# Head maxima in an attention layer: turned by TensorE, or by VectorE's 32x32 transposition

### What is the reference?

```python
q = (einsum('bnd,ed->bne', y, Wq) + bq).reshape(b, n, H, 64).transpose(0, 2, 1, 3)   # k, v alike
att = softmax(einsum('bhqd,bhkd->bhqk', q, k) / 8, axis=-1)
out = einsum('bhqk,bhkd->bhqd', att, v).transpose(0, 2, 1, 3).reshape(b, n, H * 64)
out = einsum('bne,de->bnd', out, Wo) + bo
```

### Which lines change?

VectorE writes the negated maxima as float16 into the first 16 of 32 columns of `mneg` (the rest is set to zero once) and transposes that as four blocks of 32x32. The result has, in each block of 32 partitions, 16 rows of 32 queries; four transfers for each of the two rows of `mb`, eight in place of two, bring them there. The shift is no longer added to the row: it is the per-partition bias of the exponential, after the scale of 1/8, from a tile that GpSimd fills once. TensorE's turning matmul and the reordering around it are gone.

```diff
@@ -37,8 +37,9 @@
 NORM = 2
 RING = 4
 MXH = 2 * T
+SQ = 32
 OFF = 10
-SHIFT = 8.0 * math.log(256.0)
+SHIFT = math.log(256.0)
 LOW = -3.0e38
 PQ = 2 * P
 OB = 4
@@ -53,7 +54,7 @@
 
 CREDIT, DMA_CREDIT, OB_CREDIT = 2, 16, 4
 QK_STORES = (32, 48)
-M_LOADS, SET_LOADS = 80, 128
+M_LOADS, SET_LOADS, M_STORES = 80, 128, 128
 
 
 def macaron_kernel(nc, y, wq_t, wk_t, wv_t, wo_t, bq, bk, bv, bo, w_gate, w_up, w_down, out):
@@ -98,8 +99,9 @@
         qscale = sb("qscale", [P, T * D // QB], F32)
         qinv = sb("qinv", [P, T * D // QB], F32)
 
-        mrow = sb("mrow", [T, 2, P], F16)
-        mneg = sb("mneg", [P, 2, T], F32)
+        mneg = sb("mneg", [P, 2, SQ], F16)
+        mrow = sb("mrow", [P, 2, SQ], F16)
+        shift = sb("shift", [P, 1], F32)
         mx = sb("mx", [P, 2, MXH], F32)
 
         def tiles(a, n):
@@ -233,7 +235,7 @@
         scores, exps, split_v, split_p, pv = sem("scores"), sem("exps"), sem("split_v"), sem("split_p"), sem("pv")
         diff_done, relu_done, base_done, max_done = (
             sem("diff_done"), sem("relu_done"), sem("base_done"), sem("max_done"))
-        mneg_ready, max_turned, mrow_done = sem("mneg_ready"), sem("max_turned"), sem("mrow_done")
+        mneg_clear, mneg_ready, mrow_done = sem("mneg_clear"), sem("mneg_ready"), sem("mrow_done")
         ocopy, inv_done = sem("ocopy"), sem("inv_done")
         o_summed, o_scaled, ohi_done, olo_done = sem("o_summed"), sem("o_scaled"), sem("ohi_done"), sem("olo_done")
 
@@ -246,7 +248,7 @@
         out_rows = out.rearrange("o (t p) d -> p (o t) d", p=P)
 
         AHEAD = MXH + OFF
-        TURN = (MXH - OFF + 1, 2 * MXH - OFF + 1)
+        FULL = (MXH - OFF, 2 * MXH - OFF)
         HEADS_MAX = H * MXH
 
         X_CODES = [[1, 2, 2, 2, 3, 3, 3, 3], [4 + i // 2 for i in range(PAIRS)]]
@@ -312,8 +314,9 @@
 
             def store_mrow(a):
                 for row in (0, DK):
-                    sp.dma_start(mb[row:row + 1, a, :].rearrange("o (t p) -> o t p", t=T), mrow[:, a, :]
-                                 ).then_inc(mrow_in[a], 16)
+                    dst = mb[row:row + 1, a, :].rearrange("o (t s p) -> o t s p", t=T, p=SQ)
+                    for s in range(P // SQ):
+                        sp.dma_start(dst[:, :, s, :], mrow[s * SQ:s * SQ + T, a, :]).then_inc(mrow_in[a], 16)
 
             store_qk(0, 0, slice(0, P))
             store_qk(1, 1, slice(P, 2 * P))
@@ -467,6 +470,7 @@
                 pool.wait_ge(qk_out[1][b], DMA_CREDIT + QK_STORES[1] * PAIRS // 2)
             nc.gpsimd.memset(mb[:, :, :], 0.0).then_inc(pads, 1)
             nc.gpsimd.memset(one, 1.0).then_inc(pads, 1)
+            nc.gpsimd.memset(shift[:, :], SHIFT).then_inc(pads, 1)
             pool.wait_ge(bias_added, 1)
 
             nc.gpsimd.tensor_tensor(x[:, :, :], x[:, :, :], bo_all[:, :].unsqueeze(1).broadcast_to([P, T, D]), ALU.add
@@ -677,10 +681,12 @@
             def exp(s, p):
                 g = PS * p + s
                 act.wait_ge(scores, g + 1)
+                if g == 0:
+                    act.wait_ge(pads, 3)
                 if s >= LEAD:
                     act.wait_ge(pv, CREDIT + g - RING + 1)
                 nc.scalar.activation(pf[:, s % RING, :].rearrange("p (b c) -> p b c", b=2),
-                                     ps[:, 2 * (s % 2):2 * (s % 2) + 2, :], ACT.Exp, scale=DK ** -0.5
+                                     ps[:, 2 * (s % 2):2 * (s % 2) + 2, :], ACT.Exp, scale=DK ** -0.5, bias=shift[:, 0:1]
                                      ).then_inc(exps, 1)
 
             def copy_o(u, p):
@@ -704,13 +710,11 @@
                 for j in range(0, PS, 2):
                     g = 2 * MXH * p + AHEAD + j
                     ahead = not (last and j + LEAD >= PS)
-                    if j - 1 in TURN and g <= HEADS_MAX:
-                        relu(g - 1)
                     if g < HEADS_MAX:
                         relu(g)
                     if ahead:
                         exp(j + LEAD, p)
-                    if j + 1 not in TURN and g + 1 < HEADS_MAX:
+                    if g + 1 < HEADS_MAX:
                         relu(g + 1)
                     if ahead:
                         exp(j + LEAD + 1, p)
@@ -962,14 +966,19 @@
             def row_of_max(h):
 
                 dve.wait_ge(max_done, MXH * (h + 1))
-                nc.vector.tensor_reduce(mneg[:, h % 2, :], mx[:, h % 2, :].rearrange("p (q k) -> p q k", k=2),
+                if h == 0:
+                    dve.wait_ge(mneg_clear, 1)
+                if h >= 2:
+                    dve.wait_ge(mrow_done, h - 1)
+                nc.vector.tensor_reduce(mneg[:, h % 2, 0:T], mx[:, h % 2, :].rearrange("p (q k) -> p q k", k=2),
                                         AX.X, ALU.max, negate=True).then_inc(mneg_ready, 1)
 
-            def put_row(h):
-
-                dve.wait_ge(max_turned, h + 1)
-                nc.vector.tensor_scalar(mrow[:, h % 2, :], ps[0:T, 7, 0:P], SHIFT, None, ALU.add
-                                        ).then_inc(mrow_done, 1)
+            def turn_row(h):
+
+                dve.wait_ge(mneg_ready, h + 1)
+                if h >= 2:
+                    dve.wait_ge(mrow_in[h % 2], M_STORES * (h // 2))
+                nc.vector.transpose(mrow[:, h % 2, :], mneg[:, h % 2, :]).then_inc(mrow_done, 1)
 
             def split(s, p, last=False):
                 r, n = s % RING, pool_share(s, last)
@@ -994,6 +1003,7 @@
                                                scalar=1.0 / WS, in1=v3[:, :, DK:2 * DK], op0=ALU.mult,
                                                op1=ALU.subtract).then_inc(vlo_done, 1)
 
+            nc.vector.memset(mneg[:, :, :], 0.0).then_inc(mneg_clear, 1)
             for t in range(T):
                 if t:
                     pair_max(2 * t - 1)
@@ -1002,7 +1012,7 @@
             pair_max(MXH - 1)
             row_of_max(0)
             v_low(T - 1)
-            put_row(0)
+            turn_row(0)
             for g in range(MXH, AHEAD - 1):
                 pair_max(g)
             for s in range(VLEAD):
@@ -1012,18 +1022,15 @@
                 last = p == PAIRS - 1
                 for j in range(PS):
                     g = 2 * MXH * p + AHEAD + j - 1
-                    turn = j in TURN and not (last and j == TURN[1])
-                    if turn:
-                        row_of_max(2 * p + TURN.index(j) + 1)
-                    else:
-                        if j - 1 in TURN and g <= HEADS_MAX:
-                            pair_max(g - 1)
-                        if g < HEADS_MAX:
-                            pair_max(g)
+                    full = j in FULL and not (last and j == FULL[1])
+                    if g < HEADS_MAX:
+                        pair_max(g)
+                    if full:
+                        row_of_max(2 * p + FULL.index(j) + 1)
                     if not (last and j + VLEAD >= PS):
                         split(j + VLEAD, p, last)
-                    if turn:
-                        put_row(2 * p + TURN.index(j) + 1)
+                    if full:
+                        turn_row(2 * p + FULL.index(j) + 1)
                     if j % STEPS == NORM - 1 and (p or j >= STEPS):
                         invert(2 * UNITS * p + j // STEPS - 1)
             invert(2 * UNITS * PAIRS - 1)
@@ -1216,16 +1223,9 @@
                 h, n = g // MXH, g % MXH
                 if g:
                     pe.wait_ge(max_done, g)
-                if n == 0 and h:
-                    pe.wait_ge(mrow_done, h)
                 nc.tensor.matmul(ps[:, 7, :], mq[DK:P, h % 2, n // 2 * P:(n // 2 + 1) * P],
                                  mk[DK:P, h % 2, n % 2 * QW:(n % 2 + 1) * QW], start=True, stop=True
                                  ).then_inc(base_done, 1)
-
-            def turn_max(h):
-                pe.wait_ge(mneg_ready, h + 1)
-                nc.tensor.matmul(ps[0:T, 7, 0:P], mneg[:, h % 2, :], ident[:, :], start=True, stop=True
-                                 ).then_inc(max_turned, 1)
 
             pe.wait_ge(k0_done, PAIRS)
             pe.wait_ge(dk_done, PAIRS)
@@ -1253,7 +1253,7 @@
                 if s % HS == 0:
                     n = p + s // PS + 1
                     pe.wait_ge(set_in[a], SET_LOADS * n)
-                    pe.wait_ge(mrow_in[a], 32 * n)
+                    pe.wait_ge(mrow_in[a], M_STORES * n)
                 if s >= 2:
                     pe.wait_ge(exps, g - 1)
                 q = slice(b * QW, (b + 1) * QW)
@@ -1293,7 +1293,6 @@
                 if i == 1:
                     last.then_inc(pv, 1)
 
-            turn_max(0)
             diff(MXH)
             for g in range(MXH + 1, AHEAD):
                 if g == MXH + OFF // 2:
@@ -1306,8 +1305,6 @@
                 last = p == PAIRS - 1
                 for j in range(0, PS, 2):
                     ahead = not (last and j + LEAD >= PS)
-                    turn = j + 1 in TURN and not (last and j + 1 == TURN[1])
-                    late = j - 1 in TURN
```

(17 more changed lines are left out.)

### Where does the old version spend its time?

The page is one execution under the profiler, slowest core; times in us unless marked ns, Lnnn a source line. Parts: engine busy times, 40 slices in busy tenths (PEclk is TensorE's granted clock), DMA queues, the critical chain, the costliest instruction groups (busy, mean ns, idle before and its releaser), DMA issues.

```text
span 1258.6 us, 35213 instructions
## 1 busy us (share of the span) xinstructions
PE 1131.2 (90%) x13979; PEld 698.3 (55%) x13979; DVE 1119.8 (89%) x2062; ACT 982.0 (78%) x1308; POOL 757.6 (60%) x885
## 2 busy tenths in 40 slices
PE   1578677699999999999999999999999999998776
PEld 0354222266666666666666666666666666667654
DVE  6887987599999999999999999999999999884786
ACT  2446776598898989898898989888898989667743
POOL 4740021057766777677767776777667776993541
PEclk9899989799999999999999999999999999999987
DMA  4002966705051414415050522315051412000000
GB/s 120 1 1 85 324 259 219 193 2 111 3 111 27 86 26 87 96 18 111 3 111 2 111 63 50 78 35 111 2 111 27 86 43 45 3 2 2 2 13 22
DMA packets 65636, 88.10 MB, mean 70 GB/s; under 512 B 39040, under 2 KB 48192, under 8 KB 65472
## 3 DMA queue, kind: packets, MB, share of 16 engines
q1 hardware_dynamic: 65472, 85.84, 27.8%
HBM read 58.36 MB, written 27.33 MB: 68 GB/s over the span
## 4 chain that ended last, share of the span: by engine, by line
PE 75%; DVE 9%; ACT 6%; POOL 4%; issue 4%; DMA 2%; SPq 0%; ACTq 0%; POOLq 0%; DVEq 0%
PE ps L1266 26%; PE ps L1287 20%; PE ps L1211 11%; PE ps L1291 9%; PE ps L1135 2%; POOL arena L484 1%; ACT arena L665 1%; PE ps L1239 1%; PE ps L1110 1%; DMA dk_lo<-arena 1%; DVE arena L800 1%; DVE arena L992 1%; DVE arena L834 1%; PE ps L1363 1%; ACT arena L572 1%
## 5 line engine op out<-in xcount | busy, mean ns | idle before, releaser
L977 DVE TENSOR_TENSOR arena<-arena 128x768 f16<-128x768 f32 (+1 forms) x512 | 570.8, 1117 | 12.5 <-ACT arena L682 12.5
L682 ACT ACTIVATE arena<-ps 128x1024 f32<-128x1024 f32 x512 | 522.5, 1027 | 43.6 <-PE ps L1266 36.7
L484 POOL TENSOR_TENSOR arena<-arena 128x256 f16<-128x256 f32 (+1 forms) x512 | 345.1, 676 | 294.1 <-ACT arena L682 294.1
L1287 PEld LDWEIGHTS ps<-arena 128*128 128x128 bf16 x4096 | 358.5, 97 | 113.8 <-issue 73.1
L1266 PE MATMUL ps<-arena 64*128 64x512 f16 x3328 | 408.4, 378 | 0.0
L1287 PE MATMUL ps<-arena 128*128 128x129 f16 x4096 | 399.3, 222 | 3.8 <-POOL arena L484 3.3
L958 DVE CUSTOM_DVE_ANT_0 arena<-ps,arena 128x512 f32<-128x512 f32 x512 | 351.8, 687 | 54.3 <-PE ps L1221 49.8
L1291 PE MATMUL ps<-arena 128*128 128x65 f16 x4096 | 388.8, 193 | 0.0
L665 ACT ACTIVATE arena<-ps 128x512 f32<-128x512 f32 x512 | 305.1, 596 | 79.5 <-PE ps L1211 74.9
L1291 PEld LDWEIGHTS ps<-arena 128*128 128x128 f16 x4096 | 362.7, 98 | 0.0
L1266 PEld LDWEIGHTS ps<-arena 64*128 64x128 f16 x3328 | 164.6, 95 | 163.2 <-issue 2.8
(11 more groups left out here) (131 smaller groups left out, 1002.4 us busy)
## 6 DMA issues: line engine op xcount, KB each, us to landing
arena<-q_hi SPq DMA_DIRECT2D x64, 256.0 KB, 5.1
v_all<-arena SPq DMA_DIRECT2D x16, 516.0 KB, 2.7
arena<-v_all SPq DMA_DIRECT2D x16, 516.0 KB, 9.7
arena<-dk_hi SPq DMA_DIRECT2D x32, 256.0 KB, 4.1
arena<-q_lo SPq DMA_DIRECT2D x32, 256.0 KB, 6.1
arena<-dk_lo SPq DMA_DIRECT2D x32, 256.0 KB, 6.8
q_hi<-arena SPq DMA_DIRECT2D x8, 512.0 KB, 2.6
q_lo<-arena SPq DMA_DIRECT2D x8, 512.0 KB, 2.6
```

What stands on the lines that cost most here:

```text
L484: nc.gpsimd.tensor_tensor(pl[:, r, 0:n], pf[:, r, 0:n], pf[:, r, 0:n].bitcast(BF16)[:, 1::2], ALU.subtract).then_inc(split_p, 1)
L682: nc.scalar.activation(pf[:, s % RING, :].rearrange("p (b c) -> p b c", b=2), ps[:, 2 * (s % 2):2 * (s % 2) + 2, :], ACT.Exp, scale=DK ** -0.5
L977: nc.vector.tensor_tensor(pl[:, r, n:2 * QW], pf[:, r, n:2 * QW], pf[:, r, n:2 * QW].bitcast(BF16)[:, 1::2], ALU.subtract).then_inc(split_ ...
L1287: nc.tensor.matmul(o, pf[:, r, cols].bitcast(BF16)[:, 1::2], vt, start=(k == 0 and i == 0 and q % 2 == 0), stop=False, skip_group_check=True)
```

### How long did it take before?

| | |
|---|---|
| median of 3 runs | 1260.61 us (1256.11 to 1260.93) |
| profiled execution, its span | 1260.4 us, 1258.6 us |
| busy: TensorE, VectorE, ScalarE, GpSimd | 1131.2, 1119.8, 982.0, 757.6 us |
| granted TensorE clock, mean | 0.97 |
| steps of attention | from about 236 to 1142 us of the span |
| turning matmul L1227 | 32 instructions, median 282 ns each |
| VectorE reduction L965 | 173 ns |
| VectorE row with shift L971 | 16 of them, median 271 ns |
| transfer of `mrow` L315 | 32, median 571 ns to issue, 1.7 us to landing |

### Faster or slower?

New time over old: 0.9912, so faster.

The kernel after takes 1246.60 us (median of 4, 1245.70 to 1247.49), the kernel before, with its runs beside these, 1258.36 us (1255.77 to 1260.93): a ratio of 0.9912, 95% interval 0.9892 to 0.9931. The profiled execution took 1245.7 us, with a span of 1243.5 us.

What follows compares the result with a forecast made beforehand. TensorE, busy 199.54 of 200 us in attention, was taken to set the pace. From 1260.6 us, less 17.4 for turns, plus 1.5 for VectorE and 1.0 for the start, came 1245.7; predicted 1246 us, range 1240 to 1253.

Steps and rivals of the forecast that it cites:

- The main cause: Attention's turns: each costs 1.16 us through two float32 matmuls and a reordering; with both removed, all units take about 13.8 us.
- TensorE's time counts in full: Attention, 300 to 500 us: TensorE, busy 199.54 of 200 us, sets the pace; VectorE's additions count beyond a small slack.
- The number of turns: Within attention's steps: 15 turns at 1.16 us each, so 17.4 us go.
- VectorE's price: At each turn: transposition of 0.1 to 0.2 us and reduction behind the last maximum; 0.1 us a turn, 1.5 us allowed.
- The start: Before attention's first score: issuing 8 transfers takes 4.9 us instead of 1.23 for 2, costing about 1 us, once.
- The strongest way to the other side: Later heads: transfers landing after 16 instead of 7 us, about 2 us wait each, 1276 us; slower overall given 0.04.
- a start of 1260.6 us: Whole kernel before: the time from which the forecast's gains and costs were counted, 1260.6 us.

### Why was the prediction right?

**The outcome.** 1246 us was predicted, 1246.6 measured, from 1258.4 before. The main cause is what was named: a turn, where the finished maxima of one head are made into a row, no longer costs TensorE, the engine that sets the pace, anything. Two units of eight steps at a turn lasted 14.03 + 14.75 us and last 13.81 + 13.80 us; the stretch from the first unit's end to the last fell from 880.9 to 864.6 us. One run divides the 1.16 us of a turn (14.03 + 14.75 less twice 13.81). With only the old order of the maxima put back into the kernel after, it took 1255.83 us, and two units 13.59 + 14.75 us, 0.72 us more than after; the old float32 matmul makes up the other 0.44 us (14.03 less 13.59), and in the trace of before it parts two matmuls that otherwise start 0.09 us apart by 0.51 us. So the larger part of the gain isn't the matmul that was removed but the order that it forced: three of the matmuls that make the maxima's pieces (`diff`, each with its `base`) in one pair of steps, where a diff has to wait for ScalarE's `relu` to empty the one bank.

**How the cost was read.** The claim was that TensorE's time counts in full, since it was busy 199.5 of 200 us. One float32 matmul put back alone into the kernel after, in a place where nothing waits for its result, cost 0.64 us a turn for 0.39 us of instructions, and the kernel took 1252.53 us; some 0.2 us of the 0.64 came from parting a diff and a base that otherwise run together (0.64 less the 0.44 of the old place; no run changes the place alone). The page alone would have given 16 turns of two matmuls of 0.28 us, 9 us. The distance between equal events (the copies that end the units) gave the whole cost, waits included, and was the better guide.

**The number of turns was off by one.** Fifteen were counted, at 1.16 us. The last turn has no maxima behind it to be pushed together. ScalarE's copies that end the units around it, before and then after:

```profile
1064.81 0.60 ACT L692 ACTIVATE arena<-ps 128x516 f32<-128x516 f32 x1
1078.82 0.60 ACT L692 ACTIVATE arena<-ps 128x516 f32<-128x516 f32 x1 [0.86 <-PE ps L1291]
1091.11 0.60 ACT L692 ACTIVATE arena<-ps 128x516 f32<-128x516 f32 x1 [0.43 <-PE ps L1291]
```

```profile
1050.56 0.60 ACT L698 ACTIVATE arena<-ps 128x516 f32<-128x516 f32 x1
1064.49 0.60 ACT L698 ACTIVATE arena<-ps 128x516 f32<-128x516 f32 x1 [0.60 <-PE ps L1291]
1076.86 0.60 ACT L698 ACTIVATE arena<-ps 128x516 f32<-128x516 f32 x1 [0.25 <-PE ps L1291]
```

The two units take 14.01 + 12.29 us before and 13.93 + 12.37 us after, the same 26.30 us. 14 x 1.16 = 16.2 us is the term, not 17.4. That the matmul's 0.44 us isn't gained there either has another reason, which no run isolates: with the old order and no matmul the two units took 13.59 + 12.37 = 25.96 us, so there the new order is 0.34 us longer than the old one.

**VectorE's price was nought.** 1.5 us were allowed, 0.1 us a turn, for the transposition (estimated at 0.1 to 0.2 us, measured 0.20) and the reduction that now stands directly behind the last maximum. In the trace the reduction starts 0.03 us after the accumulator's reading, and the units don't grow. With one more transposition of 0.20 us at each turn they stayed at 13.81 us and the kernel took 1243.60 us; with two additions there, which took 1.35 us together and pushed the work behind them back by 1.2 us, the unit grew by 0.85 us and the kernel took 1254.15 us. So some 0.35 us of delay a turn are absorbed, and the change stays within that. This slack doesn't show as idle time: VectorE is busy for 198.30 of 200 us with and without the added transposition. It lies in VectorE's splits of the exponential, which wait for GpSimd: they take 0.95 us with no GpSimd instruction beside them and up to 1.39 us otherwise. Behind the added transposition the next split took 1.21 instead of 1.30 us, and the maximum after it came no later.

**The start cost less than allowed.** 1 us was allowed for eight transfers in place of two ahead of attention's first score. Issuing them took 5.02 us instead of 1.23, and TensorE waited 0.43 us. From the first reduction of maxima to the first score it was 7.57 us before and 7.95 us after, so 0.4 us. The rest of what the first unit's end came later (2.4 us in these two traces) lies ahead of the reduction (1.0 us) or goes with TensorE's clock, as far as these figures tell: between 230 and 262 us it was granted at 0.66 of full speed, against 0.76 before.

**The strongest way to the other side didn't come about.** The small transfers were feared to land 16 us after their turn and to hold up each head. They landed after 1.7 us, 3.2 at most, and no later head waited, with nearly 14 us between a turn and the head's first score.

**What was not foreseen: the exponential.** With its bias from a tile it takes 1115 ns instead of 1027, 37 us more of ScalarE in all. It cost next to nothing: without the bias the steps took 864.2 us in place of 864.6, with the units that have maxima at 13.81 us either way, and the last four units, which have none, at 12.74 instead of 12.83 us. The Trainium skill, ScalarE: Activation LUTs, "What ACT_TABLE_LOAD costs", states that each pointer operand of an activation adds about 93 ns; the trace agrees, with 91 ns between the medians of 1025 and 1116.

**Where a part of the hit is luck.** The prediction took 14.9 us off a start of 1260.6 us. In the traces the steps lost 16.3 us: 16.2 by fourteen turns, 0.5 by the one unit of before that had stalled, less 0.4 for the longer exponential in the last four units. Outside the steps the trace after is 1.2 us longer, 0.4 of it the start, and so the spans differ by 15.1. Too many turns (1.2 us) and the exponential left out (0.4) were offset by what was allowed too much for VectorE (1.5) and the start (0.6). The medians, though, differ by only 11.8. The median of more runs of the kernel before is 1258.4 (1257.8 and 1258.9 beside the later runs): with the right start the same terms would have given 1243.5 us, and a start 2 us too high hides 3 us of gain that the medians don't show.

These 3 us are looked for outside the steps, since three more traces with TensorE's work as in the kernel after gave 864.2 to 864.8 us for the steps; of the kernel before there is only one trace, so that its steps are as constant is assumed. With the bias left out the kernel spent 374.7 us outside, against 378.9, with another granted clock behind the steps (1.00 in place of 0.96 over 40 us, 0.85 in place of 0.80 over the next 35). The kernel after, run again, gave 1246.62 us. But executions of one kernel scatter by more than 3 us too: the kernel before took 1254.8 to 1261.9 us in 24 of them, and the one with a second transposition 1238.9 to 1246.3 in four. Whether the change itself costs something outside the steps, or the clock happened to differ, stays open.

### What carries over to other kernels?

Where an engine is at 99%, look for events that recur once per unit of work and take their distances: units that are longer than their neighbours give the whole price of what happens there, waits included, which the busy time of the instructions hides (here 1.16 us against 0.39 us). An engine that is listed as 99% busy may still have slack, if some of its instructions last longer only because they wait for another engine; what tells is whether the units grow when it is given more to do. A small operation whose result needs a bank that a pipeline uses costs more by the order that it forces than by itself; a path through engines with slack and a few small transfers is worth it, if the transfers have time to land. Count separately the events at the ends of a loop, where what they disturb may be missing.

### What did the runs show of the hardware?

- VectorE's addition of 128x128 float32 from and to the on-chip memory took 213 ns in the one case of 30 in which no GpSimd instruction ran beside it, and 416 to 699 ns in the others, where it ended 0.08 to 0.09 us after a GpSimd instruction did. The Trainium skill, SBUF — State Buffer, "SBUF: two separate sides", states that VectorE and GpSimd share one pair of ports, which the first to start of a GpSimd instruction and a VectorE one in a two-port mode holds to its end; these ends agree with that. The transposition of 128x32 16-bit elements showed no such spread: 197 to 205 ns in the kernel after, 15 of its 16 beside a GpSimd instruction.
- VectorE's subtraction over 128x768 elements, the split, took 945 to 955 ns in the 107 cases between 300 and 1040 us of the kernel after in which no GpSimd instruction ran beside it, and up to 1392 ns in the others. All 255 that took over 1100 ns ended 0.81 to 0.82 us after a GpSimd instruction had ended. So a VectorE that is busy for 99% of the time was in part waiting.
- Two matmuls of 64 rows each, on different halves of the array, that start together cost TensorE about 0.22 us a pair (13.81 less 13.59), though each is listed with 0.39 us. Parted by another matmul, each held it for 0.31 to 0.32 us, start to start.
- Eight transfers of 1 KB in a row took 5.02 us to issue, 0.63 us each; before, two of 4 KB took 1.23 us, 0.62 us each.
- Behind the steps the granted clock differed from trace to trace over the same instructions (0.96, then 0.80, in the kernels before and after; 1.00, then 0.85, without the bias), and the time there by about 4 us (115.3 and 111.2 us). What sets it isn't shown.
